# Layer 2's output stage: pairs of chunks, the third branch in two halves of the array, norm weights folded into the projection, deeper load buffers

## The diff under test

The stage works on pairs of chunks, 32 in all, in one loop over all images. The third branch of the two chunks of a pair fills the 128 partitions of one slot (64 rows each), so three slots hold two chunks, and products on that slot use half of the array each. The norm's weight is multiplied into the projection's weight once, its bias goes through the projection once; the multiplication by the inverse root comes after the projection, in PSUM. The affine step on ScalarE is gone. y and z have 4 buffers of one chunk (2 before), xn and x1 have 3 buffers of a pair (4 of a chunk before), and the load of xn waits for the skip sum, not for the residual. (Old bodies are in the listing above and are left out here, but for the loads.)

```diff
+    YZ_RING, G_RING, X_RING = 4, 4, 3
...
+        ps = ctx.enter_context(nc.psum_tensor("m1_ps", [128, 8, T], fp32))
+        STAT, OUT, BIAS = 3, 5, 7
+        op_ps, stat_ps, out_ps = ps[:, 0:3, :], ps[:, STAT:STAT + 2, :], ps[0:HALF, OUT:OUT + 2, :]
...
-            def image(b):
-                for c in range(NCHUNK):
-                    m = b * NCHUNK + c
-                    wait(sp, gated_ready, m - 1)
-                    sp.dma_start(yb[:, c % 2, :, :], Yv[b, c]).then_inc(yz_in[c % 2], 16)
-                    sp.dma_start(zb[:, c % 2, :, :], Zv[b, c]).then_inc(yz_in[c % 2], 16)
-                    wait(sp, res_ready, m - 3)
-                    sp.dma_start(xnb[:, c % 4, 0, :], XN[b][:, 0, c * T:(c + 1) * T]).then_inc(x_in[c % 4], 16)
-                    sp.dma_start(xnb[0:CB, c % 4, 1, :], XN[b][0:CB, 1, c * T:(c + 1) * T]).then_inc(x_in[c % 4], 16)
-                    sp.dma_start(x1b[:, c % 4, :, :], x1[b][:, :, c * T:(c + 1) * T]).then_inc(x_in[c % 4], 16)
-
-            over_batches(sp, image)
+            sp.dma_start(ln_w_third[0:CB, :], ln_w_in[0:CB, :]).then_inc(const_in, 16)
+            sp.dma_start(ln_w_third[CB:, :], ln_w_in[0:CB, :]).then_inc(const_in, 16)
+            def load_yz(m):
+                b, c = divmod(m, NCHUNK)
+                slot = m % YZ_RING
+                wait(sp, gated_ready, m - YZ_RING + 1)
+                sp.dma_start(yb[:, slot, :, :], Yv[b, c]).then_inc(yz_in[slot], 16)
+                sp.dma_start(zb[:, slot, :, :], Zv[b, c]).then_inc(yz_in[slot], 16)
+            def load_x(p):
+                b, slot, columns = p // PER_IMAGE, p % X_RING, columns_of(p)
+                first = p % PER_IMAGE * 2 * T
+                wait(sp, v_ready, p - X_RING + 1)
+                sp.dma_start(xnb[:, slot, 0:2, :].rearrange("p a j -> p (a j)"), XN[b][:, 0, columns]).then_inc(x_in[slot], 16)
+                for side in range(2):
+                    sp.dma_start(xnb[side * CB:(side + 1) * CB, slot, 2, :],
+                                 XN[b][0:CB, 1, first + side * T:first + (side + 1) * T]).then_inc(x_in[slot], 16)
+                wait(sp, res_ready, (p - X_RING + 1) * 2)
+                sp.dma_start(x1b[:, slot, :, :, :].rearrange("p h a j -> p h (a j)"),
+                             x1[b][:, :, columns]).then_inc(x_in[slot], 16)
+            for p in range(PAIRS):
+                load_yz(2 * p)
+                load_yz(2 * p + 1)
+                if p:
+                    load_x(p - 1)
+            load_x(PAIRS - 1)
...
+            for half in range(2):
+                for slot in range(2):
+                    last = pe.matmul(ps[0:HALF, BIAS, half:half + 1], w_proj[:, slot, half * HALF:(half + 1) * HALF],
+                                     ln_b[:, slot:slot + 1], start=slot == 0, stop=slot == 1)
+            last.then_inc(bias_done, 1)
+            pe.wait_ge(weights_ready, 2)
+            def out_proj(p):
+                pe.wait_ge(gated_ready, 2 * p + 2)
+                wait(pe, v_ready, p)
+                for side in range(2):
+                    g = (2 * p + side) % G_RING
+                    for r in range(2):
+                        pe.matmul(ps[r * CB:(r + 1) * CB, side, :], w_out[:, :], gated[:, g, r, :], start=True, stop=True)
+                for side in range(2):
+                    g = (2 * p + side) % G_RING
+                    last = pe.matmul(ps[side * CB:(side + 1) * CB, 2, :], w_out[:, :], gated[:, g, 2, :],
+                                     start=True, stop=True)
                 last.then_inc(op_done, 1)
+            def over_channels(src):
+                for side in range(2):
+                    pe.matmul(ps[:, STAT + side, :], ones[:, :], src[:, side, :], start=True, stop=False)
+                for side in range(2):
+                    rows = slice(side * CB, (side + 1) * CB)
+                    last = pe.matmul(ps[:, STAT + side, :], ones[rows, :], src[rows, 2, :], start=False, stop=True)
+                return last
+            def mean(p):
+                pe.wait_ge(v_ready, p + 1)
+                wait(pe, lnv_ready, p)
+                over_channels(v[:, p % 2, :, :]).then_inc(mean_done, 1)
+            def variance(p):
+                pe.wait_ge(sq_ready, p + 1)
+                over_channels(sq[:, :, :]).then_inc(var_done, 1)
+            def project(p, half):
+                pe.wait_ge(cen_ready, p + 1)
+                wait(pe, res_ready, 2 * p + half)
+                wide = slice(half * HALF, (half + 1) * HALF)
+                for side in range(2):
+                    pe.matmul(ps[0:HALF, OUT + side, :], w_first[:, wide], cen[:, p % 2, side, :], start=True, stop=False)
+                for side in range(2):
+                    rows = slice(side * CB, (side + 1) * CB)
+                    last = pe.matmul(ps[0:HALF, OUT + side, :], w_third[rows, wide], cen[rows, p % 2, 2, :],
+                                     start=False, stop=True)
                 last.then_inc(out_done, 1)
+            for i in range(PAIRS + 2):
+                if i >= 2:
+                    project(i - 2, 0)
+                if 1 <= i <= PAIRS:
+                    mean(i - 1)
+                if i < PAIRS:
+                    out_proj(i)
+                if i >= 2:
+                    project(i - 2, 1)
+                if 1 <= i <= PAIRS:
+                    variance(i - 1)
...
+            def squares(p):
+                act.wait_ge(cen_ready, p + 1)
+                wait(act, var_done, p)
+                act.activation(sq[:, :, :], cen[:, p % 2, :, :], ACT.Square).then_inc(sq_ready, 1)
+            def root(p):
+                act.wait_ge(var_done, p + 1)
+                act.activation(lnv[:, :, :], stat_ps, ACT.Ln, bias=eps[:, :]).then_inc(lnv_ready, 1)
+                act.wait_ge(lnv_ready, p + 1)
+                wait(act, scaled, 2 * p)
+                act.activation(rstd[:, :, :], lnv[:, :, :], ACT.Exp, scale=-0.5).then_inc(rstd_ready, 1)
+            def store(p):
+                act.wait_ge(res_ready, 2 * p + 2)
+                act.dma_start(out_v[p // PER_IMAGE][:, :, columns_of(p)],
+                              res[:, p % 2, :, :, :].rearrange("p h a j -> p h (a j)")).then_inc(stored[p % 2], 16)
+            for i in range(PAIRS + 2):
+                if 1 <= i <= PAIRS:
+                    squares(i - 1)
+                if i >= 2:
+                    store(i - 2)
+                if 1 <= i <= PAIRS:
+                    root(i - 1)
...
+            dve.tensor_scalar(w_first[:, :], w_proj[:, 0, :], ln_w[:, 0:1], None, ALU.mult)
+            dve.tensor_scalar(w_third[:, :], w_third[:, :], ln_w_third[:, 1:2], None, ALU.mult).then_inc(weights_ready, 1)
+            dve.wait_ge(bias_done, 1)
+            dve.tensor_tensor(bias[:, :], ps[0:HALF, BIAS, 0:2], proj_b[:, :], ALU.add).then_inc(weights_ready, 1)
+            dve.wait_ge(weights_ready, 2)
+            def add_skip(p):
+                dve.wait_ge(op_done, p + 1)
+                dve.wait_ge(x_in[p % X_RING], (p // X_RING + 1) * 64)
+                wait(dve, cen_ready, p - 1)
+                dve.scalar_tensor_tensor(v[:, p % 2, :, :], xnb[:, p % X_RING, :, :], skip[:, 0:1], op_ps,
                                          ALU.mult, ALU.add).then_inc(v_ready, 1)
+            def centre(p):
+                dve.wait_ge(mean_done, p + 1)
+                wait(dve, sq_ready, p - 1)
+                wait(dve, out_done, 2 * p - 2)
+                for side in range(2):
+                    rows = slice(side * CB, (side + 1) * CB)
+                    dve.tensor_tensor(cen[rows, p % 2, 2, :], v[rows, p % 2, 2, :], ps[rows, STAT + side, :], ALU.subtract)
+                dve.tensor_tensor(cen[:, p % 2, 0:2, :], v[:, p % 2, 0:2, :], stat_ps, ALU.subtract).then_inc(cen_ready, 1)
+            def finish(p, half):
+                dve.wait_ge(out_done, 2 * p + half + 1)
+                dve.wait_ge(rstd_ready, p + 1)
+                dve.tensor_tensor(out_ps, out_ps, rstd[0:HALF, :, :], ALU.mult).then_inc(scaled, 1)
+                if half == 0:
+                    wait(dve, stored[p % 2], 16 * (p // 2))
+                dve.wait_ge(scaled, 2 * p + half + 1)
+                dve.scalar_tensor_tensor(res[:, p % 2, half, :, :], out_ps, bias[:, half:half + 1],
+                                         x1b[:, p % X_RING, half, :, :], ALU.add, ALU.add).then_inc(res_ready, 1)
+            for i in range(PAIRS + 2):
+                if i >= 2:
+                    finish(i - 2, 0)
+                if 1 <= i <= PAIRS:
+                    centre(i - 1)
+                if i < PAIRS:
+                    add_skip(i)
+                if i >= 2:
+                    finish(i - 2, 1)
...
+            for m in range(B * NCHUNK):
+                slot = m % YZ_RING
+                pool.wait_ge(yz_in[slot], (m // YZ_RING + 1) * 32)
+                wait(pool, op_done, m // 2 - G_RING // 2 + 1)
```

(119 more changed lines are left out.)

## The computation

```python
# in _mamba, for each branch:
y = y * _silu(z)
return y @ out_proj_w.T              # 128 -> 64 channels
# branch:
return ym + skip_scale * xn
...
y = jnp.concatenate([y1, y2, y3], axis=2)        # 3 x 64 = 192 channels
y = _ln(y, norm_w, norm_b)                       # (y - mean) * rsqrt(var + eps) * w + b
y = y @ proj_w.T + proj_b
...
x = x + y                                        # residual
```

## The kernel as it stood

| | |
|---|---|
| time, median of 3 | 30645.63 us (30641.72 to 30652.83) |
| profiled execution: its time / its span | 30641.48 us / 30639.7 us |
| busy share PE / DVE / ACT / POOL, whole span | 79% / 87% / 53% / 79% |
| first instruction of the changed stage (its first load) | 29701.17 us |
| 29730 to 30640 us, busy: PE / DVE / ACT / POOL | 654.86 / 392.09 / 241.78 / 209.67 of 910 us |
| same stretch: granted TensorE clock, mean DMA share, GB/s | 0.87, 0.59, 186 |
| four projection products (8 passes) at 30116.72 us | 3.60 us |

### Its profile

How to read it: one execution, slowest core, us unless ns; L and a number is a source line. 1 busy time by engine, 2 the same in 40 slices (tenths; PEclk the granted TensorE clock), 3 DMA queues, 4 the chain that set the end, 5 groups by cost and what they waited for, 6 DMA issues and landing times. The chain is left out here.

```text
span 30639.7 us, 217449 instructions
## 1 busy us (share of the span) xinstructions
PE 24095.3 (79%) x57214; PEld 9165.7 (30%) x57214; DVE 26756.3 (87%) x22439; ACT 16129.4 (53%) x26407; POOL 24333.7 (79%) x10344
## 2 busy tenths in 40 slices
PE   8777777777777777777777777775699888888877
PEld 3222222222222222222222222222244322222222
DVE  8899999999999999999999999995411599999984
ACT  2455555555555555555555555553222455555552
POOL 1699999999999999999999999994100466666652
PEclk9899999999999999999999999998899999999998
DMA  6433333333333333333333333335522444444455
GB/s 208 172 132 134 132 133 134 132 134 130 134 134 133 133 132 133 134 133 133 133 132 134 134 132 134 132 133 199 176 74 74 142 166 165 166 166 167 166 172 184
DMA packets 1141977, 4379.93 MB, mean 143 GB/s; under 512 B 251344, under 2 KB 289248, under 8 KB 775392
## 3 DMA queue, kind: packets, MB, share of 16 engines
q1 hardware_dynamic: 1034832, 4016.81, 36.0%
q10 hardware_dynamic: 105904, 349.22, 3.2%
HBM read 3706.94 MB, written 658.64 MB: 142 GB/s over the span
## 5 line engine op out<-in xcount | busy, mean ns | idle before, releaser
L794 POOL TENSOR_TENSOR s_dbu<-s_du,s_b_sb 128x1536 f32<-128x1536 f32 (+1 forms) x5634 | 19172.1, 3404 | 1463.7 <-DVE s_h L856 1437.5
L856 DVE TENSOR_TENSOR_SCAN s_h<-s_dA,s_state,s_dbu 128x512 f32<-128x512 f32 x15296 | 18641.1, 1264 | 621.8 <-ACT s_dA L721 615.5
L721 ACT ACTIVATE s_dA<-s_delta,s_negA 128x512 f32<-128x512 f32 x15360 | 10325.9, 685 | 6095.6 <-DVE s_h L856 6080.2
L596 PE MATMUL s_y_ps<-s_hc,s_ident 128*128 128x512 f32 x22528 | 10818.9, 603 | 0.6 <-DVE s_hc L866 0.5
L866 DVE TENSOR_TENSOR s_hc<-s_h,s_c_ps 128x1024 f32<-128x1024 f32 x5632 | 6721.1, 1193 | 251.3 <-issue 229.3
L803 POOL TENSOR_TENSOR s_hc_pool<-s_h,s_c_sb 128x512 f32<-128x512 f32 x4096 | 6675.4, 1630 | 1.1 <-DVE s_h L856 0.8
L586 PE MATMUL s_c_ps<-s_bc,s_sel 96*128 96x512 bf16 x7168 | 2556.1, 392 | 4957.8 <-DVE s_hc L866 4953.3
L596 PEld LDWEIGHTS s_y_ps<-s_hc,s_ident 128*128 128x128 f32 x22528 | 4389.9, 195 | 3497.6 <-issue 3189.0
L604 PE MATMUL s_y_ps<-s_hc_pool,s_ident 128*128 128x512 f32 x8192 | 4223.5, 597 | 0.0
L586 PEld LDWEIGHTS s_c_ps<-s_bc,s_sel 96*128 96x128 bf16 x7168 | 574.9, 97 | 8719.2 <-DVE s_hc L866 8191.2
L811 POOL TENSOR_TENSOR s_du<-s_delta,s_u 128x1536 f32<-128x1536 f32 (+1 forms) x450 | 1219.5, 2710 | 2431.5 <-ACT s_delta L708 2380.6
(11 more groups left out here) (142 smaller groups left out, 13767.1 us busy)
## 6 DMA issues: line engine op xcount, KB each, us to landing
s_b_sb<-rows SPq DMA_DIRECT2D x1794, 1024.0 KB, 4.7
s_c_sb<-rows SPq DMA_DIRECT2D x1024, 1024.0 KB, 6.2
s_u<-U SPq DMA_DIRECT2D x257, 768.0 KB
Y<-s_yo ACTq DMA_DIRECT2D x256, 768.0 KB, 3.3
m_y<-Y SPq DMA_DIRECT2D x192, 1024.0 KB, 7.5
s_u<-U SPq DMA_DIRECT2D x193, 256.0 KB
U<-f_row SPq DMA_DIRECT2D x24, 2048.0 KB, 17.3
U<-f_col SPq DMA_DIRECT2D x24, 2048.0 KB, 7.1
```

The lines of the kernel that those rows point to most:

```text
L596: last = pe.matmul(y_ps[:, t, :], ident[:, :], hc[:, s % 2, j, :], start=False, stop=s == NS - 1 and j // nd == ng - 1)
L721: act.activation(dA[:, n % DECAYS, :], delta[g % 2][:, t, :], ACT.Exp, scale=negA[g % 2][:, a:a + 1]).then_inc(dA_ready, 1)
L794: pool.tensor_tensor(dbu[:, s % AHEAD, :, :], a, b, ALU.mult).then_inc(dbu_ready, 1)
L856: dve.tensor_tensor_scan(h[:, s % (2 * GROUP), j, :], dA[:, (n * J + j) % DECAYS, :], dbu[:, s % AHEAD, j, :], initial, ALU.mult, ALU.add) ...
```

## On the chip

New time over old: 0.9878, so faster.

The changed kernel takes 30,272.11 us (median of four runs, 30,257.9 to 30,290.92) against 30,647.66 us before (also the median of four): a ratio of 0.9878, 95% interval 0.9862 to 0.9894, or 376 us less. In the profiled executions the output stage, from its first load to the end of the span, went from 938.5 us (29701.2 to 30639.7) to 577.8 us (29699.3 to 30277.1), so 361 us less; it starts at the same time within 2 us, so the rest of the kernel is as it was.

The account below looks back on a forecast made before the run. It took a per-chunk x1 load latency plus a four-engine chain to bound the output stage; afterwards 32 x 17.5 = 560, plus 45, gives 605 us, saving 334 of 939: 30,312 us, range 30,235 to 30,440.

Parts of the forecast that it names:

- The loop through the x1 load sets the chunk's 17.24 us: Layer 2's output stage: residual frees x1 buffer, load follows, VectorE idles 7.69 us, then a serial chain; 17.24 us per chunk.
- The scaling that waits out GpSimd and the affine step leave the chain: Output stage: multiplying cen by rstd, 2381 ns against 1217 ns for same-size centring, and ScalarE's affine leave the serial chain.
- Half-array products run two at a time: TensorE, output stage: overlapping half-array products make about 30 passes a pair, 44 without overlap; 13.5 us at 0.45 us each.
- 17.5 us a pair: Time taken for each pair of chunks in the changed output stage; 32 pairs give 560 us.
- the transfers alone 16.8 us: Output stage's DMA: 168.6 MB, 59.1% busy over 910 us before, so 538 us if never idle, 16.8 us a pair.
- 18.8 us of TensorE: TensorE's time per pair in the output stage if about 30 passes each take the mean of 628 ns.
- 45 us of constants, fill and drain: Output stage's time outside the 32 pairs, added to their 560 us.
- 605 us foretold: Whole output stage after the change, from 939 us before; 334 us saved.

## Afterwards

### Why the prediction was right

The main cause of the 376 us is that the loads may run further ahead of the residual that frees their buffers. SyncE issues all loads in order and in the kernel before waited 643.9 us of the stage's 939 us for a residual four chunks back; in the changed kernel this wait is 124.8 us. In the kernel before, with nothing changed but 8 buffers of one chunk for xn and x1 in place of 4, that wait was gone and the kernel took 30,334.94 us against 30,623.21 us before on the same chip: 288 us less. (By the traces the stage fell from 938.5 to 636.1 us, 302 of the 361 us that the whole change takes off it, but these are stages of two chips.) The prediction gave 30,312 us; 30,272 us was measured.

- *The loop through the x1 load sets the chunk's 17.24 us.* Right for the stretch that it was read from. Of VectorE's idle time ahead of the skip sum, 319 us in the stage, 247 us were the wait for x1; with 8 buffers none of this was left, and 53.6 us that TensorE ends. It is not the time of every chunk: 64 times 17.24 us would be 1,103 us, more than the stage. In an image four of the eight skip sums start 16 to 18 us after the one before; one starts about 28 us after it and three 3.6 to 10 us, and an image takes 113 to 116 us. The prediction did not see that the same wait on SyncE also held up the next y and z, nor how much the clock would give back: granted 0.86 of full speed with gaps of up to 8 us between products, 1.00 (its level of 2.4 GHz) once the gaps were gone.
- *The scaling that waits out GpSimd and the affine step leave the chain.* Right in mechanism, small in effect: with both still in place and only the buffers added the stage had already fallen to 636 us. The scaling took 2381 ns on average in SBUF and takes 1225 ns on PSUM. In the kernel before the 27 scalings with no GpSimd instruction beside them took 1.22 to 1.23 us, the 37 others 3.2 us on average. The Trainium skill, "GPSIMD Engine Reference", section Specifications, lists GpSimd's SBUF interfaces as shared with VectorE, with contention from VectorE instructions that have two SBUF inputs or run in a 2-port mode. The trace agrees: the multiplication with both inputs in SBUF is the one that stretched, those with one input in PSUM kept their 1.2 to 1.3 us beside GpSimd.
- *Half-array products run two at a time.* Right: four half-array passes took 1.10 us where four full ones took 1.93 us. The old products, run back to back at full clock, took 8.93 us a chunk, 17.9 us for two; the new ones, with most of z's transfers left out, 14.6 us a pair. With all buffers and one loop but the old products the stage took 611.6 us, 34 us more than the changed kernel's 577.8 us on another chip; by medians, each against its own chip's kernel before, the difference is 63 us. So what the shorter products are worth is not settled.
- *17.5 us a pair, the transfers alone 16.8 us.* The mis-sized term: 16.5 us were measured. The prediction set it between the 16.8 us of transfers and 18.8 us of TensorE, 30 passes at the mean of 628 ns. But 628 ns is the length of one pass, and passes overlap: those 512 passes kept TensorE busy for 247.1 us, 0.48 us each, by which 30 passes are 14.5 us, about the 14.6 us that the products took when most of z was left out. In the changed kernel the length of such a pass is 659 ns on average, no shorter, so the mean says nothing of the pace. The 16.8 us of transfers was a good guess but no floor: with the same bytes, 67 of 168 MB of them in rows half as long, a pair took 15.3 us in the profiled execution. Over 32 pairs the 1 us is 32 us.
- *45 us of constants, fill and drain.* 577.8 - 32 x 16.5 = 50 us: right within 5. So the stage took 578 us in place of the 605 us foretold, 32 us less by the pairs and 5 us more by the rest; the other 13 us between forecast and result lie in the spread of runs, 33 us from the fastest to the slowest.
- *Transfers are the limit.* Shown: with most loads of z left out, 47 of 168 MB, and the work on the engines as it was, a pair took 14.6 us, against 16.5 us with them (17.3 us on the same chip, with a fourth buffer for x), and TensorE was busy 400 of 405 us. The loop through the residual is not the limit: with a fourth buffer for x SyncE's wait for a residual fell from 124.8 to 0.7 us, the x1 load was issued earlier, landed 17.1 us after its issue in place of 12.2 us, and brought nothing (a stage of 599 us, on another chip than the changed kernel's 578 us). More buffers for y and z, for which SyncE waited then (109.5 us), were not tried.

What stays open: how the last 58 us of the stage split between the buffers for y and z, the single loop and the shorter products (24 us for the first two together, measured on one chip; for the rest 34 us by the stages, across chips, or 63 us by the medians), whether the fourth buffer of x or the chip made that run's stage 21 us longer, and what a semaphore of its own for x1, which the skip sum waits for and does not read, would be worth. The part of the 288 us that comes from the clock was not separated from the part that comes from the wait.

### What to carry to other kernels

An engine that issues all loads in order takes its slowest wait to all of them: look which result frees the buffer of the load that lands last, and count how many steps of work lie between that and its use; a few more buffers may be worth more than rewritten arithmetic. Look also whether an instruction waits for a load that it does not read. Before a chain is shortened, see what the next limit is by letting loads run ahead: here four more buffers brought TensorE to 411 of 435 us, and all the rest of the work could win only what lies between that and the final limit. When a wait for a load remains after the change, issue it earlier as a test; if it only lands later, leave out some of the bytes to see whether the transfers are the limit. A full DMA share by itself does not say so, nor does the mean length of overlapping passes say what TensorE needs.

### What the runs showed of the hardware

- Rows of 4 KB moved no more than rows of 2 KB at a DMA share of 1.04: 331 and 332 GB/s in two profiled executions with long rows for x (without branch 2) and the stores, 353 GB/s with short ones. These are 67 of the 168 MB, and the times of the two kernels overlap. The Trainium skill, "Perfetto Trace Analysis", section DMA Optimizations, says that batching small transfers into larger ones, 2 KB into 4 KB or 8 KB as its example, "can dramatically improve throughput". Taken as rows, these runs do not show it from 2 to 4 KB.
- The DMA share does not tell the rate: 1.06 went with 303 GB/s (TensorE busy 500.66 of 507 us), 1.04 with 331 GB/s and, for the same bytes in shorter rows, 1.04 with 353 GB/s.
- At a DMA share of 0.99, a load issued earlier landed later (17.1 us against 12.2 us, 768 KB each; two chips).
- TensorE's clock came back when its gaps went: 0.86 to 1.00 with more buffers as the only change.
